# The end of a head attention in another order, and the small experts moved ahead of the large ones

## The chip, the cores and the metric

The program runs on all 8 cores of one Trainium2 chip. Each core computes two of the sixteen batches on its own; nothing is exchanged between cores. The time of a run is that of the slowest core, in device microseconds. Engines are named as in the profile: PE is TensorE (PEld its weight loads), ACT ScalarE, DVE VectorE, POOL GpSimd, SP the queue that loads the weights.

## What is computed

One decoder layer on x of 16 batches, 128 tokens and 256 features, cut to its frame:

```python
x = _layernorm(x + self_attention(x))          # stage A, 32 heads of 8
x = _layernorm(x + cross_attention(x, ctx))    # stages L and B: the head attention, fp8 rounding
x = _layernorm(x + ffn(x))                     # stage C: the experts
def ffn(x):
    w, sel = _routing(x, gate_w)               # the best 4 of 32, weights of sum 1
    cw_large = zeros(T, 32).at[rows, sel].add(w)
    cw_small = zeros(T, 16).at[rows, sel // 2].add(w)
    large = moe(x, Wg, Wu, Wd, cw_large)       # 32 experts, inner width 96
    small = moe(x, cWg, cWu, cWd, cw_small)    # 16 experts, inner width 128
    return large + 0.05 * small
def moe(x, Wg, Wu, Wd, cw):
    a = silu(x @ Wg[e]) * (x @ Wu[e]) * cw[:, e]
    return sum over e of a @ Wd[e]
```

## The kernel before

Every engine runs a list of instructions written out by hand, in order; between engines stand semaphores, so an engine that waits holds up all that is behind it in its list. Full precision is had by splitting an operand into a high and a low part and adding three products (high by high, low by high, high by low).

**Head attention (stage B).** The work is cut into 16 half units h = 0 to 15: four pairs of head groups, two batches, and for each the attention on the layer's own keys and the one on the context. The engines pass through them in a pipeline. For one half unit: PE turns the normalized queries and keys (`turn_q`, `turn_k`, into the banks `T_QP` and `T_KO`), ACT keeps them (`keep_qk`, L927 and L930), PE makes the scores (`scores`, L1144), DVE takes the maxima (`maxima`, L999), ACT the exponentials (`exps`, L937), DVE the reciprocals of their sums (`sums`, L1004), POOL scales the probabilities (`weights`, L863), PE turns them (`turn_p`, L1153), ACT keeps them (`keep_p`, L943), PE weighs the values (`weigh`, L1160), and DVE scales the result (`scaled`, L1009). Two half units make a unit, whose result DVE rounds to fp8 by `rounding_begins` (L644 to L646), `rounding_adds` (L1021) and `rounding_ends` (L1024); PE multiplies it by the output weights (`out_product`, L1175) and DVE adds it to the residual `xres` (`add_out`, L1029). The last two half units, 14 and 15, are written out behind the loop on each engine. Between them stands the start of the experts: `at_end` puts the layernorm of batch 0 (`enter_moments`, `enter_norm`, L177) into DVE's list, its turning into PE's, and the splitting of the first expert weights into ACT's. POOL splits the first expert weights too (L1319), once `enter_norm` is done.

**Experts (stage C).** All inner columns are cut into 40 tiles of 128: 24 of the 32 large experts (several experts meet in a tile), then 16 of the small ones, one each. For a tile t: SP loads its weights, ACT and POOL split them (L1339, L1319), PE makes gate and up products (`up`, 12 matmuls, L1529 to L1531), ACT the silu (L1366), DVE the product of both (`gate`, L1420). PE spreads the routing weights of the tile's columns by a product with a one-hot table (`weights`, one matmul, L1538, `sel` by `cwT`), DVE multiplies by them (`hidden`, L1470), ACT and DVE split the result (`hidden_high` L1379, L1472), and PE multiplies by the down weights (`down`, 6 matmuls, L1546 to L1548). All 40 tiles add up in the two PSUM banks `bank_out`, which begin with the residual (`keep_x`, L1555). The one-hot products need the routing, a chain of some twenty small DVE instructions, one turn on PE (`turn_weights`, L1512) and one copy on ACT. Until it is there, PE runs ahead with `up`; a tile's later steps follow three, then two, then one tile behind (`hidden_after`).

Of the kernel before, what the change touches and what calls it, by code (L numbers as in the profile page):

```python
# [782 lines left out]
def stage_b(nc, a, sem, sb, banks, xres, ident, e, a_done):  # L783
# [209 lines left out]
    def vector(dve, meanwhile, then, at_end):  # L993
# [81 lines left out]
        rounding_begins(UNITS - 1, 0)  # L1075
        at_end(dve, 1)
# [3 lines left out]
        rounding_begins(UNITS - 1, 1)  # L1080
        rounding_adds(UNITS - 1, 1)
# [161 lines left out]
def late_buffers(sb):  # L1243
# [3 lines left out]
    e.sel = sb("sel", [P, TILES * P], F32R)  # L1247
# [422 lines left out]
```

## Time and profile before

| what | value |
|---|---|
| time, median of 3 runs (lowest to highest) | 282.49 us (282.25 to 283.68) |
| the profiled execution: its time | 282.13 us |
| its span on the slowest core (core 6); the other cores | 280.3 us; 279.0 to 279.9 us |
| busy share of the span, PE / PEld / DVE / ACT / POOL | 87% / 75% / 68% / 67% / 59% |

The span runs from the first to the last instruction of a core; 1.8 us of the execution's time lie around it. The head attention ends and the experts begin at about 178 us of the span of core 6, whose rows are shown below.

### The profile page before, as it was taken

Reading aid. Unit: us, or ns where it says so; the run is one execution under the profiler, and the core shown is the slowest. Engines: PE = TensorE matmul, PEld = TensorE weight load, DVE = VectorE, ACT = ScalarE, POOL = GpSimd, SP = SyncE. Lnnn points to the kernel's source line nnn. Section 1 sums busy time; section 2 is a strip of 40 time slices with the busy share of each in tenths; the row PEclk is TensorE's granted clock in tenths of the full one; section 3 lists DMA queues with packets and bytes.
Section 4 is the critical chain, followed back from the end, with each engine's and each line's share of the span. In section 5 each row is a group of like instructions: output and inputs, shape, how many; then the busy total and the mean of one; then the engine's idle time right before and its main releaser. Section 6 shows DMA issues by size and latency. Waiting matters only on the chain.

```text
span 280.3 us, 5086 instructions; the slowest of 8 cores (279.0 to 280.3 us)
## 1 busy us (share of the span) xinstructions
PE 244.5 (87%) x1628; PEld 210.6 (75%) x1628; DVE 190.3 (68%) x558; ACT 188.7 (67%) x537; POOL 164.0 (59%) x202
## 2 busy tenths in 40 slices
PE   3869988868799899999997757989889999999992
PEld 1448555767678788879886634889889999999991
DVE  1678785888665789898898887465545555555554
ACT  1188985238999999999999654446555666666520
POOL 3086001623769775975656242938776988888822
PEclk9997999979999999999999975599999999999997
DMA  5712800290005999614004002363535675660001
GB/s 132 189 69 81 223 0 0 91 278 8 0 5 138 286 339 328 203 64 75 2 0 75 2 1 57 110 171 115 172 118 163 169 178 170 177 189 24 2 0 37
DMA packets 11147, 31.13 MB, mean 111 GB/s; under 512 B 2545, under 2 KB 4338, under 8 KB 10482
## 3 DMA queue, kind: packets, MB, share of 16 engines
q1 hardware_dynamic: 9280, 19.53, 24.2%
q0 software_dynamic: 1296, 11.01, 14.1%
q10 hardware_dynamic: 546, 0.27, 0.6%
q8 instruction: 13, 0.21, 0.3%
q14 instruction: 12, 0.10, 0.2%
HBM read 32.65 MB, written 0.26 MB: 117 GB/s over the span
## 4 chain that ended last, share of the span: by engine, by line
PE 39%; ACT 25%; DVE 22%; issue 5%; POOL 5%; DMA 1%; POOLq 0%; ACTq 0%; DVEq 0%
ACT sb_b_probs L937 6%; PE bank L1529 5%; PE bank L1531 5%; PE bank L1530 5%; ACT sb_probs L269 4%; ACT sb_normed L910 3%; PE bank L1546 3%; PE bank L1548 3%; PE bank L1547 3%; POOL sb_b_probs L863 3%; PE bank L1144 2%; PE bank L1538 2%; ACT sb_normed L917 1%; ACT sb_pT_h L276 1%; DVE sb_b_magic L645 1%
## 5 line engine op out<-in xcount | busy, mean ns | idle before, releaser
L1319 POOL TENSOR_TENSOR sb_e_wl<-sb_e_raw,sb_e_wh 128x768 fp32r<-128x768 f32 x40 | 74.5, 1871 | 21.0 <-ACT sb_e_wh L1339 19.9
L1529 PE MATMUL bank<-sb_x_h,sb_e_wh 128*128 128x256 f32 x160 | 45.5, 285 | 0.0
L1530 PE MATMUL bank<-sb_x_h,sb_e_wl 128*128 128x256 f32 x160 | 45.3, 283 | 0.0
L1531 PE MATMUL bank<-sb_x_l,sb_e_wh 128*128 128x256 f32 x160 | 45.2, 283 | 0.0
L1379 ACT ACTIVATE sb_e_hid_h<-bank 128x256 fp32r<-128x256 f32 x40 | 15.4, 385 | 36.5 <-DVE bank L1470 35.0
L1339 ACT ACTIVATE sb_e_wh<-sb_e_raw 128x768 fp32r<-128x768 f32 x40 | 33.3, 844 | 0.0
L1529 PEld LDWEIGHTS bank<-sb_x_h,sb_e_wh 128*128 128x128 f32 x160 | 30.8, 192 | 0.0
L1530 PEld LDWEIGHTS bank<-sb_x_h,sb_e_wl 128*128 128x128 f32 x160 | 30.7, 192 | 0.0
L1531 PEld LDWEIGHTS bank<-sb_x_l,sb_e_wh 128*128 128x128 f32 x160 | 30.7, 192 | 0.0
L1472 DVE TENSOR_TENSOR sb_e_hid_l<-bank,sb_e_hid_h 128x256 fp32r<-128x256 f32 x40 | 17.0, 425 | 19.5 <-ACT sb_e_hid_h L1379 19.5
L863 POOL TENSOR_TENSOR sb_b_probs<-sb_b_probs,sb_b_precip 128x256 f32<-128x256 f32 x32 | 21.1, 680 | 12.7 <-DVE sb_b_precip L1004 12.2
L937 ACT ACTIVATE sb_b_probs<-bank,sb_b_negmax 128x128 f32<-128x128 f32 x64 | 23.3, 410 | 4.2 <-DVE sb_b_negmax L999 4.1
L910 ACT ACTIVATE sb_normed<-bank,sb_b_nbias,sb_b_nrstd 128x128 f32<-128x128 f32 x64 | 25.1, 528 | 1.4 <-POOL sb_b_nbias L856 1.4
L1098 PE MATMUL bank<-sb_w,sb_xq_h 128*128 128x512 f32 (+1 forms) x64 | 22.8, 370 | 3.2 <-DVE sb_xq_l L770 3.1
L1470 DVE TENSOR_TENSOR bank<-sb_e_gated,bank 128x256 f32<-128x256 f32 x40 | 17.1, 428 | 11.9 <-PE bank L1538 11.9
L168 POOL TENSOR_SCALAR sb_ln_veps<-sb_ln_mv 128x1 f32<-128x1 f32 x8 | 1.9, 232 | 38.8 <-DVE sb_ln_mv L173 38.8
L1546 PE MATMUL bank<-sb_e_wh,sb_e_hid_h 128*128 128x256 f32 x80 | 22.8, 285 | 0.8 <-DVE sb_e_hid_l L1472 0.8
L1420 DVE TENSOR_TENSOR sb_e_gated<-sb_e_sg,bank 128x256 f32<-128x256 f32 x40 | 16.8, 421 | 8.8 <-ACT sb_e_sg L1366 4.7
L1548 PE MATMUL bank<-sb_e_wh,sb_e_hid_l 128*128 128x256 f32 x80 | 22.6, 283 | 0.0
L1547 PE MATMUL bank<-sb_e_wl,sb_e_hid_h 128*128 128x256 f32 x80 | 22.5, 282 | 0.0
L855 POOL TENSOR_TENSOR sb_b_nrstd<-sb_b_nvar,sb_b_minus_half 128x6 f32<-128x6 f32 x16 | 21.7, 1357 | 1.3
L1099 PE MATMUL bank<-sb_w,sb_xq_l 128*128 128x512 f32 (+1 forms) x64 | 21.2, 351 | 0.0
(199 smaller groups left out, 689.4 us busy)
## 6 DMA issues: line engine op xcount, KB each, us to landing
sb_e_raw<-w_tiles SPq DMA_DIRECT2D x40, 384.0 KB, 3.7
sb_w<-w_pairs POOLq DMA_DIRECT2D x4, 1536.0 KB, 8.6
sb_sel<-sel POOLq DMA_DIRECT2D x1, 2560.0 KB, 12.9
sb_wc_raw<-wc_pairs SPq DMA_DIRECT2D x4, 512.0 KB, 4.2
sb_wp<-wproj_pairs POOLq DMA_DIRECT2D x4, 512.0 KB, 8.0
sb_xT<-xT SPq DMA_DIRECT2D x1, 256.0 KB, 3.8
sb_w_o<-w_oT SPq DMA_DIRECT2D x1, 256.0 KB, 2.6
sb_xres<-x SPq DMA_DIRECT2D x1, 256.0 KB, 4.7
```

The costliest lines, as they stand in the source:

```text
L863: pool.tensor_tensor(probs[:, s, own], probs[:, s, own], ap_bcast(precip[:, s, own], 2, P), ALU.mult).then_inc(p_ready, 1)
L910: ins = act.activation(normed[:, s, i, :], bank_q[s][:, i * XD:(i + 1) * XD], ACT.Identity, bias=nbias[:, s, i:i + 1], scale=nrstd[:, s, i ...
L937: ins = act.activation(probs[:, s, i, :], bank_s[s][:, i * P:(i + 1) * P], ACT.Exp, bias=negmax[:, s, i:i + 1], accum_out=psum_[:, s, i:i ...
L1098: pe.matmul(out, e.x_h[:, b, kind, c, :], w8[gp % 2][:, c, cols], start=(c == 0), stop=False)
L1319: pool.tensor_tensor(w_l[k][:], e.raw[t % RAWS][:], w_h[k][:].bitcast(F32), ALU.subtract).then_inc(w_ready, 1)
L1339: act.activation(w_h[k][:], e.raw[t % RAWS][:], ACT.Copy).then_inc(w_high, 1)
L1529: pe.matmul(bank[:, 0:NT], w_h[k][:, col], e.x_h[:, c, :], start=(c == 0), stop=False)
L1530: pe.matmul(bank[:, 0:NT], w_l[k][:, col], e.x_h[:, c, :], start=False, stop=False)
L1531: mm = pe.matmul(bank[:, 0:NT], w_h[k][:, col], e.x_l[:, c, :], start=False, stop=(c == KC - 1))
L1546: pe.matmul(out, hid_h[p][:, own(b)], wd_h, start=False, stop=False)
L1547: pe.matmul(out, hid_h[p][:, own(b)], wd_l, start=False, stop=False)
L1548: mm = pe.matmul(out, hid_l[p][:, own(b)], wd_h, start=False, stop=(t == TILES - 1))
```

## The change

**The end of the head attention.** PE makes the scores of half unit 15 right behind the turning of its queries and keys, ahead of an output product and of the turning of probabilities 14. For that ACT puts `keep_qk(15)` between the second and the third head of the exponentials of 14, runs the exponentials of 15 behind them, and its first work for the experts comes last. DVE takes the maxima of 15 ahead of the reciprocals of 14, and `enter_norm` (`at_end(dve, 1)`) moves behind the last `rounding_begins`.

**The experts.** The 16 small tiles (`chunk`) come first. Since a small tile is one expert, its routing weight is one number per token: the tile's `gate` result goes unweighted through the split and the down product into a bank of its own (`bank_part`, two in turn), and DVE adds it to `xres` with the weight as a scalar per partition (`add_chunk`, two instructions a tile). These tiles have no one-hot product. The routing weights are turned only at step 8 for the large tiles, whose one-hot table is smaller. When the small tiles are done, `xres` is split into `sum_h` (ACT) and `sum_l` (DVE) and added to `bank_out` by four products with the identity (`join_sums`); `keep_x` is gone. The table on the host is rebuilt to match, and the identity is loaded a second time.

```diff
-        for H in range(HALVES + 1):
+        for H in range(HALVES - 2):
...
+        norm_q(HALVES - 1)
+        keep_p(HALVES - 3)
+        norm_k(HALVES - 1)
+        keep_v(HALVES - 1)
+        exps(HALVES - 2, range(XH))
+        keep_qk(HALVES - 1)
+        exps(HALVES - 2, range(XH, PH))
+        exps(HALVES - 1)
+        keep_p(HALVES - 2)
+        keep_p(HALVES - 1)
+        at_end(act)
...
         rounding_adds(UNITS - 3)
+        rounding_ends(UNITS - 3)
+        maxima(HALVES - 1)
         sums(HALVES - 2)
-        rounding_ends(UNITS - 3)
         rounding_begins(UNITS - 2)
+        sums(HALVES - 1)
         add_out(UNITS - 3)
         rounding_adds(UNITS - 2)
         rounding_ends(UNITS - 2)
-        maxima(HALVES - 1)
         scaled(HALVES - 2)
-        sums(HALVES - 1)
+        rounding_begins(UNITS - 1, 0)
         add_out(UNITS - 2)
         at_end(dve, 0)
-        rounding_begins(UNITS - 1, 0)
-        at_end(dve, 1)
         rounding_adds(UNITS - 1, 0)
         rounding_ends(UNITS - 1, 0)
         scaled(HALVES - 1)
         rounding_begins(UNITS - 1, 1)
+        at_end(dve, 1)
         rounding_adds(UNITS - 1, 1)
         rounding_ends(UNITS - 1, 1)
         at_end(dve, 2)
...
-        pe.wait_ge(k_kept, HALVES)
+        scores(HALVES - 1)
         out_product(UNITS - 3)
         turn_p(HALVES - 2)
-        scores(HALVES - 1)
         weigh(HALVES - 2)
+        turn_p(HALVES - 1)
         pe.wait_ge(y_used, UNITS - 2)
         out_product(UNITS - 2)
-        turn_p(HALVES - 1)
         weigh(HALVES - 1)
...
-    e.sel = sb("sel", [P, TILES * P], F32R)
+    e.sel = sb("sel", [P, E_TILES * P], F32R)
+    e.ident_r = sb("ident_r", [P, P], F32R)
+    e.sum_h, e.sum_l = sb("sum_h", [P, NB, D], F32R), sb("sum_l", [P, NB, D], F32R)
...
+    bank_part = (banks[3], banks[1])
...
+        pool.dma_start(e.ident_r[:], a["ident"]).then_inc(sel_loaded, 16)
...
+    ROUTED, TURNED, SUMMED, JOINED = 4, 8, NCH + 3, NCH + 6
+
+    def chunk(t):
+        return t < NCH
...
+        def keep_sums():
+            act.wait_ge(added, NB * NCH)
+            act.activation(e.sum_h[:], xres[:], ACT.Copy).then_inc(sum_high, 1)
+
+        for t in range(TILES + 1):
+            if chunk(t):
                 up(t)
-            for d in hidden_in[t]:
-                hidden_high(d)
-            if not early[t] and t < TILES:
-                up(t)
-            split_ahead(t)
+                split_ahead(t)
+                hidden_high(t)
+            else:
+                if t == NCH + 1:
+                    up(t)
+                if t > NCH:
+                    hidden_high(t - 1)
+                if NCH + 1 != t < TILES:
+                    up(t)
+                split_ahead(t)
+            if t == TURNED:
+                keep_weights()
+            if t == SUMMED:
+                keep_sums()
...
+            out = bank_hid[:, part(t)] if chunk(t) else gated[t % GATED][:]
+            dve.tensor_tensor(out, sg[t % 2][:], bank_u[t % 2][:, 0:NT], ALU.mult).then_inc(gated_ready, 1)
+
+        def low(d):
+            dve.wait_ge(h_high, d + 1)
+            dve.tensor_tensor(hid_l[d % 2][:], bank_hid[:, part(d)], hid_h[d % 2][:].bitcast(F32), ALU.subtract).then_inc(h_low, 1)
+
+        def add_chunk(d):
+            dve.wait_ge(tile_done, d + 1)
+            for b in range(NB):
+                x = xres[:, b, :]
+                if d >= 1:
+                    dve.wait_ge(added, NB * (d - 1) + b + 1)
+                dve.scalar_tensor_tensor(out=x, in0=bank_part[d % 2][:, b * D:(b + 1) * D], scalar=e.chunk_w[:, b, d:d + 1],
+                                         in1=x, op0=ALU.mult, op1=ALU.add).then_inc(added, 1)
...
+            link(dve.tensor_reduce(e.chunk_w[:], prob.rearrange("p b (c two) -> p b c two", two=NE // NCH), AX_X, ALU.add))
+            link(dve.tensor_scalar(e.chunk_w[:], e.chunk_w[:], CHUNK_SCALE, None, ALU.mult))
+
+        def stack_weights():
+            prob, high = route_psum["prob"], e.cw_stack[:, :, 0, :]
+            dve.memset(e.cw_stack[:, :, 2:, :], 0.0)
+            link(dve.tensor_copy(high.bitcast(F32R), prob))
+            dve.tensor_tensor(e.cw_stack[:, :, 1, :], prob, high, ALU.subtract).then_inc(stack_ready, 1)
+
+        def sums_low():
+            dve.wait_ge(sum_high, 1)
+            dve.tensor_tensor(e.sum_l[:], xres[:], e.sum_h[:].bitcast(F32), ALU.subtract).then_inc(sum_low, 1)
...
+        low(2)
+        add_chunk(0)
+        for t in range(3, TILES + 1):
+            if chunk(t):
                 gate(t)
-            for d in hidden_in[t]:
-                hidden(d)
-            if not early[t] and t < TILES:
-                gate(t)
+                if t >= ROUTED:
+                    add_chunk(t - 3)
+                low(t)
+            else:
+                if t - 3 < NCH:
+                    add_chunk(t - 3)
+                if t == NCH + 1:
+                    gate(t)
+                if t > NCH:
+                    hidden(t - 1)
+                if NCH + 1 != t < TILES:
+                    gate(t)
+            if t == ROUTED:
+                stack_weights()
+            if t == SUMMED:
+                sums_low()
...
+            n = t - NCH
+            if n == 0:
+                pe.wait_ge(cwT_kept, 1)
+                pe.wait_ge(sel_loaded, 32)
+                pe.wait_ge(added, NB * (NCH - 1))
+            else:
+                pe.wait_ge(hid_ready, n)
+            pe.matmul(bank_c[:, 0:NT], e.sel[:, n * P:(n + 1) * P], e.cwT[:], start=True, stop=True).then_inc(c_ready, 1)
...
+            if 2 <= t <= NCH:
+                pe.wait_ge(added, NB * (NCH if t == NCH else t - 1))
...
-        def keep_x(b):
-            pe.matmul(bank_out[b][:, 0:D], ident[:], xres[:, b, :], start=True, stop=False)
+        def join_sums():
+            pe.wait_ge(sum_low, 1)
+            for b in range(NB):
+                pe.matmul(bank_out[b][:, 0:D], e.ident_r[:], e.sum_h[:, b, :], start=False, stop=False)
+                pe.matmul(bank_out[b][:, 0:D], e.ident_r[:], e.sum_l[:, b, :], start=False, stop=False)
...
+            if t == TURNED:
+                turn_weights()
+            if t <= NCH + 1:
                 up(t)
-            for d in hidden_in[t]:
-                if d == 0:
-                    turn_weights()
-                weights(d)
-            if not early[t] and t < TILES:
+            if NCH < t <= TILES:
+                weights(t - 1)
+            if NCH + 1 < t < TILES:
                 up(t)
-            for d in summed_in[t]:
-                down(d)
+            if t >= 2:
+                down(t - 2)
+            if t == JOINED:
+                join_sums()
```

DVE's list at the last two half units, before: the reciprocals of 14, the rounding of unit 6, then the maxima (TENSOR_REDUCE) and reciprocals of 15.

```order
L1004 RECIPROCAL sb_b_precip<-sb_b_psum 128x4
L1024 TENSOR_TENSOR sb_b_catq<-sb_b_total,sb_b_magic 128x1024
L644 TENSOR_SCALAR sb_b_y<-sb_b_y 128x1024
L645 TENSOR_SCALAR sb_b_magic<-sb_b_y 128x1024
L646 TENSOR_SCALAR sb_b_magic<-sb_b_magic 128x1024
L1029 SCALAR_TENSOR_TENSOR sb_xres<-bank,sb_out_scale,sb_xres 128x256
L1021 TENSOR_TENSOR sb_b_total<-sb_b_y,sb_b_magic 128x1024
L1024 TENSOR_TENSOR sb_b_catq<-sb_b_total,sb_b_magic 128x1024
L999 TENSOR_REDUCE sb_b_negmax<-bank 128x4
```

The same place of the change, with the lines of the changed file (L1007 maxima, L1012 reciprocals, L1029 and L1032 the rounding's last two):

```order
L1032 TENSOR_TENSOR sb_b_catq<-sb_b_total,sb_b_magic 128x1024
L1007 TENSOR_REDUCE sb_b_negmax<-bank 128x4
L1012 RECIPROCAL sb_b_precip<-sb_b_psum 128x4
L644 TENSOR_SCALAR sb_b_y<-sb_b_y 128x1024
L645 TENSOR_SCALAR sb_b_magic<-sb_b_y 128x1024
L646 TENSOR_SCALAR sb_b_magic<-sb_b_magic 128x1024
L1012 RECIPROCAL sb_b_precip<-sb_b_psum 128x4
L1037 SCALAR_TENSOR_TENSOR sb_xres<-bank,sb_out_scale,sb_xres 128x256
```

The maxima of 15 have moved from behind the rounding of unit 6 to ahead of it, and ahead of the reciprocals of 14.

DVE's list where the experts' layernorm stands, before: L177 between the two parts of the rounding of the first half of unit 7.

```order
L646 TENSOR_SCALAR sb_b_magic<-sb_b_magic 128x512
L177 TENSOR_SCALAR sb_xres<-sb_xres,sb_ln_mv,sb_ln_rstd 128x256
L1021 TENSOR_TENSOR sb_b_total<-sb_b_y,sb_b_magic 128x512
L1024 TENSOR_TENSOR sb_b_catq<-sb_b_total,sb_b_magic 128x512
L1009 TENSOR_TENSOR sb_b_y<-bank,sb_smooth_r 128x512
```

And now, from the first half's last step on:

```order
L1032 TENSOR_TENSOR sb_b_catq<-sb_b_total,sb_b_magic 128x512
L1017 TENSOR_TENSOR sb_b_y<-bank,sb_smooth_r 128x512
L644 TENSOR_SCALAR sb_b_y<-sb_b_y 128x512
L645 TENSOR_SCALAR sb_b_magic<-sb_b_y 128x512
L646 TENSOR_SCALAR sb_b_magic<-sb_b_magic 128x512
L177 TENSOR_SCALAR sb_xres<-sb_xres,sb_ln_mv,sb_ln_rstd 128x256
L1029 TENSOR_TENSOR sb_b_total<-sb_b_y,sb_b_magic 128x512
L1032 TENSOR_TENSOR sb_b_catq<-sb_b_total,sb_b_magic 128x512
```

The layernorm has moved by one half: the same two instructions follow it, but those of the second half.

DVE's list of the change where the small tiles end (L1459 `add_chunk`, L1447 `gate`, L1517 `hidden`, L1451 its low part, L1507 the low part of the sums); before, this stretch held only L1420, L1470 and L1472 in turn:

```order
L1459 SCALAR_TENSOR_TENSOR sb_xres<-bank,sb_chunk_w,sb_xres 128x256 x2
L1517 TENSOR_TENSOR bank<-sb_e_gated,bank 128x256
L1451 TENSOR_TENSOR sb_e_hid_l<-bank,sb_e_hid_h 128x256
L1447 TENSOR_TENSOR sb_e_gated<-sb_e_sg,bank 128x256
L1517 TENSOR_TENSOR bank<-sb_e_gated,bank 128x256
L1451 TENSOR_TENSOR sb_e_hid_l<-bank,sb_e_hid_h 128x256
L1447 TENSOR_TENSOR sb_e_gated<-sb_e_sg,bank 128x256
L1507 TENSOR_TENSOR sb_sum_l<-sb_xres,sb_sum_h 128x512
L1517 TENSOR_TENSOR bank<-sb_e_gated,bank 128x256
```

`hidden` of tiles 17, 18 and 19 are the three L1517; the last one stands behind L1507.

## Rows read from the trace of the kernel before

**Rows 1.** The page: busy tenths of TensorE and its granted clock, 40 slices of the span
```profile
PE   3869988868799899999997757989889999999992
...
PEclk9997999979999999999999975599999999999997
```

**Rows 2.** Windows: us, busy us (x) of PE, PEld, DVE, ACT, POOL; clock, DMA, GB/s
```profile
165.00:170.00 5.00, 4.31 (x14) 2.59 (x14) 4.62 (x10) 1.77 (x4) 3.24 (x4) 0.50 0.00 0
182.00:190.00 8.00, 7.25 (x58) 6.66 (x58) 5.48 (x22) 2.93 (x7) 3.48 (x3) 1.00 0.60 159
190.00:200.00 10.00, 9.02 (x77) 8.81 (x76) 5.41 (x15) 5.96 (x13) 8.45 (x5) 1.00 0.49 140
200.00:210.00 10.00, 9.20 (x79) 8.99 (x77) 4.94 (x13) 5.79 (x13) 6.77 (x4) 1.00 0.45 139
210.00:220.00 10.00, 9.89 (x82) 9.69 (x83) 5.21 (x14) 6.04 (x14) 7.36 (x5) 1.00 0.51 155
```

**Rows 3.** Timeline, PE: start us, us, line, out<-in, [idle before <-releaser]: one-hot products
```profile
199.04 0.39 PE L1538 MATMUL bank<-sb_cwT,sb_sel 128*128 128x256 f32 x1 [0.98 <-DVE bank L1470]
...
209.91 0.39 PE L1538 MATMUL bank<-sb_cwT,sb_sel 128*128 128x256 f32 x1 [0.80 <-DVE bank L1470]
...
268.26 0.28 PE L1538 MATMUL bank<-sb_cwT,sb_sel 128*128 128x256 f32 x1
...
270.51 0.28 PE L1538 MATMUL bank<-sb_cwT,sb_sel 128*128 128x256 f32 x1
```

**Rows 4.** The page, costliest groups: busy us, mean ns of one, idle before, releaser
```profile
L1319 POOL TENSOR_TENSOR sb_e_wl<-sb_e_raw,sb_e_wh 128x768 fp32r<-128x768 f32 x40 | 74.5, 1871 | 21.0 <-ACT sb_e_wh L1339 19.9
...
L1379 ACT ACTIVATE sb_e_hid_h<-bank 128x256 fp32r<-128x256 f32 x40 | 15.4, 385 | 36.5 <-DVE bank L1470 35.0
...
L1339 ACT ACTIVATE sb_e_wh<-sb_e_raw 128x768 fp32r<-128x768 f32 x40 | 33.3, 844 | 0.0
...
L1472 DVE TENSOR_TENSOR sb_e_hid_l<-bank,sb_e_hid_h 128x256 fp32r<-128x256 f32 x40 | 17.0, 425 | 19.5 <-ACT sb_e_hid_h L1379 19.5
```

**Rows 5.** Lines by form, VectorE, 60 to 175 us: the nearest product-and-add
```profile
L1029 DVE SCALAR_TENSOR_TENSOR sb_xres<-bank,sb_out_scale,sb_xres 128x256 f32<-128x256 f32 x8 | 3.8, 480 | 1.6 <-PE bank L1175 1.6
```

**Rows 6.** Timeline, VectorE, end of the head attention
```profile
157.95 0.83 DVE L644 TENSOR_SCALAR sb_b_y<-sb_b_y 128x1024 bf16<-128x1024 bf16 x1
...
161.76 0.68 DVE L999 TENSOR_REDUCE sb_b_negmax<-bank 128x4 f32<-128x512 f32 x1
...
164.02 0.18 DVE L1004 RECIPROCAL sb_b_precip<-sb_b_psum 128x4 f32<-128x4 f32 x1 [0.98 <-ACT sb_b_probs L937]
...
166.48 0.41 DVE L177 TENSOR_SCALAR sb_xres<-sb_xres,sb_ln_mv,sb_ln_rstd 128x256 f32<-128x256 f32 x1 [0.21 <-POOL sb_ln_rstd L170]
...
167.26 1.94 DVE L1024 TENSOR_TENSOR sb_b_catq<-sb_b_total,sb_b_magic 128x512 bf16<-128x512 bf16 x1
...
171.28 0.42 DVE L1024 TENSOR_TENSOR sb_b_catq<-sb_b_total,sb_b_magic 128x512 bf16<-128x512 bf16 x1
```

**Rows 7.** Timeline, GpSimd, the same stretch
```profile
157.53 1.72 POOL L863 TENSOR_TENSOR sb_b_probs<-sb_b_probs,sb_b_precip 128x256 f32<-128x256 f32 x2 [4.08 <-DVE sb_b_precip L1004]
...
166.97 1.95 POOL L1319 TENSOR_TENSOR sb_e_wl<-sb_e_raw,sb_e_wh 128x768 fp32r<-128x768 f32 x1 [0.60 <-DVE sb_xres L177]
```

**Rows 8.** Timeline, ScalarE, the same stretch
```profile
155.67 0.37 ACT L937 ACTIVATE sb_b_probs<-bank,sb_b_negmax 128x128 f32<-128x128 f32 x1
...
156.37 0.37 ACT L937 ACTIVATE sb_b_probs<-bank,sb_b_negmax 128x128 f32<-128x128 f32 x1
...
157.72 0.58 ACT L930 ACTIVATE sb_kTb<-bank,sb_norm_b,sb_norm_w 128x256 f32<-128x256 f32 x1
```

**Rows 9.** Timeline, TensorE: the last scores
```profile
159.67 1.06 PE L1144 MATMUL bank<-sb_kTb,sb_qTb 128*128 128x128 f32 x8
```

**Rows 10.** Timeline, GpSimd and VectorE, start of the experts
```profile
180.87 3.73 POOL L1319 TENSOR_TENSOR sb_e_wl<-sb_e_raw,sb_e_wh 128x768 fp32r<-128x768 f32 x2
...
182.57 0.46 DVE L1444 TENSOR_TENSOR_SCAN bank<-sb_r_equal,sb_r_nabove,bank 128x32 f32<-128x32 f32 x2
```

More of the change, by code:

```diff
@@ L931, in keep_qk, with exps @@
                            bias=e.norm_b[:, 3 - s:4 - s], scale=e.norm_w[:, 3 - s:4 - s]).then_inc(k_kept, 1)
-        def exps(h):
+        def exps(h, heads=range(PH)):
             s = h % 2
             act.wait_ge(max_ready, h + 1)
-            for i in range(PH):
+            for i in heads:
                 ins = act.activation(probs[:, s, i, :], bank_s[s][:, i * P:(i + 1) * P], ACT.Exp,
                                      bias=negmax[:, s, i:i + 1], accum_out=psum_[:, s, i:i + 1])
-            ins.then_inc(exp_done, 1)
+            if heads[-1] == PH - 1:
+                ins.then_inc(exp_done, 1)
         def keep_p(h):
@@ L1234 @@
 NE, TOP, EH, NCH, CH = 32, 4, 96, 16, 128
+assert CH == P
 E_TILES = NE * EH // P
-TILES = E_TILES + NCH * CH // P
+TILES = NCH + E_TILES
 CHUNK_SCALE = 0.05
@@ L1300, in load_sel @@
         pool.dma_start(e.sel[:], a["sel"]).then_inc(sel_loaded, 16)
-    def hidden_after(t):
-        behind = 3 if t < 8 else 2 if t < 12 else 1
-        return min(max(t + 1 - behind, 0), TILES)
+        pool.dma_start(e.ident_r[:], a["ident"]).then_inc(sel_loaded, 16)
     STEPS = TILES + 2
-    early = [t < 13 for t in range(STEPS)]
-    hidden_in = [range(hidden_after(t - 1), hidden_after(t)) for t in range(STEPS)]
-    summed_in = [range(0)] + hidden_in[:-1]
+    ROUTED, TURNED, SUMMED, JOINED = 4, 8, NCH + 3, NCH + 6
+    def chunk(t):
+        return t < NCH
     def gpsimd(pool):
@@ L1372, in hidden_high @@
         def hidden_high(d):
-            if d == 0:
-                act.wait_ge(cwT_ready, 1)
-                act.activation(e.cwT[:], bank_w[:, 0:NT], ACT.Copy).then_inc(cwT_kept, 1)
-            act.wait_ge(hid_ready, d + 1)
+            if chunk(d):
+                act.wait_ge(gated_ready, d + 1)
+            else:
+                act.wait_ge(hid_ready, d - NCH + 1)
             if d >= 2:
@@ L1441, in route @@
             link(dve.tensor_reduce(nabove[:], above, AX_X, ALU.add))
+            low(0)
             for b in range(NB):
@@ L1450, in route @@
             link(dve.tensor_reduce(rowsum[:], prob, AX_X, ALU.add))
+            low(1)
             link(dve.reciprocal(rowsum[:], rowsum[:]))
@@ L1468, in hidden @@
             dve.wait_ge(gated_ready, d + 1)
-            dve.wait_ge(c_ready, d + 1)
+            dve.wait_ge(c_ready, d - NCH + 1)
             dve.tensor_tensor(bank_hid[:, part(d)], gated[d % GATED][:], bank_c[:, 0:NT], ALU.mult).then_inc(hid_ready, 1)
-            dve.wait_ge(h_high, d + 1)
-            dve.tensor_tensor(hid_l[d % 2][:], bank_hid[:, part(d)], hid_h[d % 2][:].bitcast(F32), ALU.subtract).then_inc(h_low, 1)
-        for t in range(STEPS):
-            if early[t] and t >= 3:
-                gate(t)
-            for d in hidden_in[t]:
-                hidden(d)
-            if not early[t] and t < TILES:
-                gate(t)
+            low(d)
+        low(2)
+        add_chunk(0)
+        for t in range(3, TILES + 1):
+            if chunk(t):
+                gate(t)
+                if t >= ROUTED:
[14 more added lines that the diff above has]
+                sums_low()
         for b in range(NB):
@@ L1632, in layout @@
     down = [np.asarray(inputs[f8 + n]).reshape(-1, P, D) for n in ("Wd", "cWd")]
-    out["w_tiles"] = np.concatenate([np.concatenate([tiles[0], tiles[2], down[0]], 2),
-                                     np.concatenate([tiles[1], tiles[3], down[1]], 2)])
+    out["w_tiles"] = np.concatenate([np.concatenate([tiles[1], tiles[3], down[1]], 2),
+                                     np.concatenate([tiles[0], tiles[2], down[0]], 2)])
     f = np.float32
```

65 lines of the change are left out of this document (22 added, 43 removed).

## The prediction, made before the changed kernel was run

> **What bounds the kernel now.** I read the page's strip of slices first, then windows of the last third, then the timelines of the engines. The strip [rows 1] (a slice is 280.3 / 40 = 7.0 us) shows PE full from about 210 us to the end, weakest in its slices from 147 to 175 us, at 8 tenths in three slices between 182 and 210, and its granted clock at half, 1.2 GHz, in the two slices from 168 to 182 us. So there are three stretches that the change touches.
>
> First the steady expert stage. At the end of the run two one-hot products stand 2.25 us apart, with no idle ahead of them [rows 3], and from 210 us PE is busy 9.89 of 10 us [rows 2]. A large tile is 19 matmuls (12 of `up`, one one-hot, 6 of `down`), so PE takes 2.25 / 19 = 0.1184 us for one. PE alone sets the time here; what ACT, DVE and POOL do is covered while it fits into 2.25 us.
>
> Second the start of the experts. PE is idle 0.75 us in 182 to 190, 0.98 in 190 to 200, 0.80 in 200 to 210 and 0.11 in 210 to 220 [rows 2]: 2.64 us. The two large pieces are the wait of the one-hot product at 199.04 and that at 209.91, both for `hidden` (L1470) of the tile ahead [rows 3], at the steps at which `hidden_after` lets the tiles follow more closely.
>
> Third the end of the head attention. DVE runs almost without a gap from the rounding of unit 6 (157.95) to the last `rounding_ends` (171.28 to 171.70); in it stand two waits of 0.98 and 0.21 us, and one L1024 of 1.94 us where its twin takes 0.42 [rows 6]. PE at half clock is busy there 4.31 of 5 us [rows 2], but what its next steps wait for is this list of DVE.
>
> **(a) The matmuls.** 16 one-hot products go and four join products of the same size come: 12 fewer, 12 x 0.1184 = **-1.42 us**. The full-row table and `keep_x` add nothing: `keep_x` stood where PE waits for the layernorm of batch 1 anyway.
>
> **(b) The waits of PE at the start.** Small tiles need no routing weights before `down`, so the 2.64 us are open to be won: **-2.64**. The bounds are 0 and 2.64. I take all of it, since a small step has a short chain: `gate` writes PSUM, ACT copies it (0.385), DVE subtracts (0.425) [rows 4], and `down` follows two steps behind.
>
> That holds if a small step stays PE's. PE: 18 x 0.1184 = 2.13 us. DVE: `gate` 0.42 and `low` 0.42 (as L1472 [rows 4]), and two additions, whose nearest row is L1029, the same operation and shape, 0.48 each [rows 5]: 1.80 us. ACT: split 0.84, hidden copy 0.39 [rows 4], silu about the same 0.38: 1.61. POOL: 1.87 [rows 4]. PE stays longest, with 0.33 us of room ahead of DVE. Without that room the additions cost whatever is above 2.13 in each of some 16 steps.
>
> One instruction type could break this: L1024 took 1.94 us, starting at 167.26, beside POOL's L1319 from 166.97 [rows 6, 7]; it has two SBUF inputs. L1472, with one input in PSUM, stays at 0.425 on the mean over all 40 tiles, while POOL's L1319 is running most of the time [rows 4]. The scans at 182.57, with PSUM, SBUF and a pointer, took 0.46 for two beside POOL's L1319 [rows 10]. So I price `add_chunk` (PSUM, SBUF and a pointer) unblocked. The Trainium skill, page "SBUF — State Buffer", section "Who interferes with whom", says that a DVE instruction with two SBUF inputs and a GpSimd instruction that reads SBUF exclude each other, the later one waiting in full, and that a DVE instruction with at most one SBUF input doesn't contend. By that rule, and these rows agree, the additions go free and only `sums_low` pays; the sum would be the one given here.
>
> **(c) New waits: +2.2 us.** At the start the chunk steps need `add_chunk` of two steps before for the bank: 0 to 1.1 us, since routing now stands ahead of the first addition on DVE; I take 0.1. At steps 17 and 18 a one-hot product waits for `hidden` of one tile before, as now at 199.04 and 209.91 (0.98 and 0.80 [rows 3]), but only one tile deep: between 0 and 0.98 each; I take 0.25 for that and 0.25 for the `down` of tile 16, which waits for the last `add_chunk`.
>
> At step 19 DVE's list holds `sums_low`, with two SBUF inputs of 128x512, ahead of `hidden(19)`. ACT splits tile 22, then copies the sums (0.84 for 768 columns, so 0.56 for 512 [rows 4]). POOL's L1319 of tile 22 begins as the split ends and lasts 1.87 [rows 4], so it is under way when `sums_low` wants to begin and holds it 1.87 - 0.56 = 1.3 us, as L1024 was held 1.94 - 0.42 = 1.5 [rows 6]. `hidden(19)` is late by that and by `sums_low`'s own length, and the one-hot product of tile 20 waits on it: 0.25 without the hold, 0.25 + 1.3 = about 1.6 with it. Bounds 0 and 2.6. In all 0.1 + 0.25 + 0.25 + 1.6 = 2.2.
>
> The second load of the identity is one more issue on POOL long before the tail; POOL waits 4.08 us before 157.53 [rows 7], which absorbs it: 0.
>
> **(d) The end of the head attention: +0.06 us.** ACT now keeps the keys of 15 ahead of two heads of the exponentials, which start 0.70 us apart [rows 8]; the key copy that ended at 157.72 + 0.58 = 158.30 ends 0.7 us earlier. The scores of 15, which ended at 159.67 + 1.06 = 160.73 [rows 9] behind an output product and a turn, can end at about 158.75, and DVE takes the maxima at 158.80 instead of 161.76 [rows 6]: 2.96 us earlier. But DVE's list isn't shortened by that: what stood before the maxima now stands behind it. From the maxima to the end of the list were 171.70 - 161.76 = 9.94 us; without the waits of 0.98 and 0.21 8.75; with the rounding and addition that move behind it, 161.76 - 157.95 = 3.81, 12.56; with 0.4 for POOL's weights of 15 (1.72 for two heads' groups [rows 7]) beside two-input roundings, 12.96. 158.80 + 12.96 = 171.76 against 171.70. The hold of L1024 doesn't go, it moves: behind `enter_norm`, which releases POOL's L1319, stand the same two instructions of the second half. Of this term the bounds are -1.5 (hold avoided) and +0.8 (the hold comes at the path's end, where nothing covers it).
>
> **The sum.** -1.42 - 2.64 + 2.2 + 0.06 = -1.80 us. The profiled execution is 282.13 (span 280.3 and 1.8 around it), so 280.33; the median of the runs lies 0.36 above that execution, so **280.7 us**. What a measurement of this kernel tells from no change is 0.5%: below 281.08 is faster, above 283.90 slower.
>
> **The rivals.**
> *The join is free* (0.20): POOL is ahead or `sums_low` falls between two of its instructions, and the waits of (c) at step 19 go down to the 0.25 of an unheld step: 280.7 - 1.3 = 279.4. For it: a hold needs the two to meet, and POOL is idle 21.0 us over its 40 L1319, mostly waiting for ACT [rows 4]. Against it: exactly that waiting lines POOL's start up with ACT's split, just ahead of the copy.
> *The tail gets shorter* (0.11): the hold of 1.5 us misses the rounding, since L1319 begins after it, or PE at the higher clock takes the tail faster: 280.7 - 1.5 = 279.2. For it: the hold hangs on the order of instructions some 0.3 us apart [rows 6, 7].
> *Nothing that can be measured* (0.15): the chunk start takes its full 1.1 (1.0 above what I took) and the tail 0.8 more, less the 0.5 of steps 17 and 18, which may be too high: 280.7 + 1.3 = 282.0.
> *The additions on DVE are the bound* (0.12), the opposite sign: `add_chunk` is held by POOL after all (it reads `xres` and the weight from SBUF, and writes SBUF). POOL is under way 1.87 of 2.13 us; a hold is half of 1.87, 0.94, in a step: DVE 1.80 + 0.94 = 2.74, 0.61 above PE, 16 steps 9.8 us: 290.5. It decides from 0.33 us of waiting in a step. Against it stand the scans [rows 10].
> The forecast has 0.42, its own range 280.0 to 281.5.
>
> **Range and chances.** The forecast with the three rivals nearby reaches from 278.8 to 282.8, with 0.4 us of unsure bounds at the lower end and 0.8 at the upper; the additions' rival lies outside, and about 0.08 of the others' ends: 0.8 inside. Faster: two thirds of the forecast (0.28), the free join 0.20, the short tail 0.11: 0.59. Same: 0.14 of the forecast and 0.13 of the third rival: 0.27. Slower: 0.12 and 0.02: 0.14.
>
> **What would show it.** Right: small tiles 2.13 us apart on PE; no PE idle over 0.3 us between 182 and 220; two additions near 0.48; the low part of the sums about 2 us long and a PE wait over 1 us before the one-hot product next to it; the maxima of 15 some 3 us nearer to the exponentials of 14, with the last rounding's end as late as before, and a 1.9 us `rounding_ends` in the second half. Wrong: additions above 0.65 us, small tiles more than 2.2 us apart, or a PE start of `up(0)` moved by more than 1 us either way.

## The result, and the profile after

The changed kernel takes 279.12 us (median of 4 runs, 278.52 to 279.20) against 282.71 us for the kernel before (4 runs, 282.25 to 283.68); the ratio of the runs is 0.9859, 95% interval 0.984 to 0.9877 (the quotient of the medians is 0.9873). That is 1.3 to 1.4% faster. The time lies inside the range of the prediction (278.8 to 282.8), but below the forecast's own range (280.0 to 281.5), and the gain is twice the 1.8 us that the sum gave. So the question is which terms were sized wrongly. In some executions the cores of one die run at a lower granted clock; two of those in this study (`pad16` once at 299.17 us, the kernel before once at 291.87) are left out of the ratios.

The slowest core of the profiled execution is now core 5, with a span of 277.3 us (275.5 to 277.3 over the cores; before 279.0 to 280.3). The page's strips of PE and its clock, to be read against [rows 1]:

```profile
PE   2778988868798899999998763699999989999991
...
PEclk9989999999999999999999997579999999999998
```

PE is full from the slice at 180 us on, where it was from 210 us on before, and has one weaker slice at 222 to 229 us. The windows of core 5 (columns as in [rows 2]) say the same in microseconds:

```profile
180.00:190.00 10.00, 10.00 (x73) 10.00 (x73) 8.11 (x31) 5.93 (x12) 6.31 (x5) 0.82 0.61 158
190.00:200.00 10.00, 10.00 (x86) 10.00 (x86) 7.72 (x22) 7.05 (x16) 8.68 (x5) 1.00 0.60 166
200.00:210.00 10.00, 10.00 (x86) 10.00 (x85) 7.27 (x19) 7.11 (x15) 8.66 (x6) 1.00 0.67 190
210.00:220.00 10.00, 9.91 (x83) 9.63 (x81) 7.65 (x21) 5.70 (x12) 7.33 (x5) 1.00 0.71 183
220.00:230.00 10.00, 9.13 (x76) 8.88 (x75) 7.00 (x14) 6.37 (x14) 7.20 (x5) 1.00 0.45 135
```

The small tiles fill PE without a gap: 86 matmuls in 10 us, where the two stretches of before from 190 to 210 us had 77 and 79 [rows 2]. What is left is the wait at the change to the large tiles. PE there (start, length, line, idle time and its releaser; the rows on either side of two waits):

```profile
217.96 0.28 PE L1613 MATMUL bank<-sb_e_wh,sb_e_hid_l 128*128 128x256 f32 x1
218.33 0.39 PE L1601 MATMUL bank<-sb_cwT,sb_sel 128*128 128x256 f32 x1
...
225.26 0.28 PE L1613 MATMUL bank<-sb_e_wh,sb_e_hid_l 128*128 128x256 f32 x1
226.41 0.38 PE L1601 MATMUL bank<-sb_cwT,sb_sel 128*128 128x256 f32 x1 [0.87 <-DVE bank L1517]
```

The second is the one-hot product of tile 20. Its row says 0.87 us idle, but between the two starts lie 1.15 us where 0.118 is the pace: 1.03 us are lost. The same holds of the waits in [rows 3]: these are the products ahead of them, and the stretch around the first use of the routing weights, in the kernel before.

```profile
185.49 0.28 PE L1531 MATMUL bank<-sb_x_l,sb_e_wh 128*128 128x256 f32 x1
186.04 0.44 PE L1512 MATMUL bank<-sb_ident,sb_cw_stack 128*128 128x128 f32 x2 [0.28 <-DVE sb_cw_stack L1459]
186.96 0.39 PE L1538 MATMUL bank<-sb_cwT,sb_sel 128*128 128x256 f32 x1 [0.47 <-ACT sb_cwT L1375]
...
197.78 0.28 PE L1538 MATMUL bank<-sb_cwT,sb_sel 128*128 128x256 f32 x1
...
208.83 0.28 PE L1538 MATMUL bank<-sb_cwT,sb_sel 128*128 128x256 f32 x1
```

From 197.78 to 199.04 are 1.26 us, so 1.14 lost where the idle column says 0.98; from 208.83 to 209.91 1.08, so 0.96 and not 0.80. A matmul's row is drawn 0.28 us long while the next can start 0.118 us after it, so an idle time counted from a row's end leaves 0.16 us of each wait out.

VectorE's list, a steady small tile and then the place of the sums, answers to [rows 4, 5]; GpSimd and ScalarE beside it:

```profile
206.81 0.43 DVE L1447 TENSOR_TENSOR bank<-sb_e_sg,bank 128x256 f32<-128x256 f32 x1 [0.58 <-PE bank L1589]
207.15 0.87 DVE L1459 SCALAR_TENSOR_TENSOR sb_xres<-bank,sb_chunk_w,sb_xres 128x256 f32<-128x256 f32 x2
207.95 0.42 DVE L1451 TENSOR_TENSOR sb_e_hid_l<-bank,sb_e_hid_h 128x256 fp32r<-128x256 f32 x1
208.96 0.43 DVE L1447 TENSOR_TENSOR bank<-sb_e_sg,bank 128x256 f32<-128x256 f32 x1 [0.58 <-PE bank L1589]
...
223.92 2.10 DVE L1507 TENSOR_TENSOR sb_sum_l<-sb_xres,sb_sum_h 128x512 fp32r<-128x512 f32 x1 [0.77 <-ACT sb_sum_h L1396]
225.94 0.41 DVE L1517 TENSOR_TENSOR bank<-sb_e_gated,bank 128x256 f32<-128x256 f32 x1
```

```profile
221.77 3.69 POOL L1328 TENSOR_TENSOR sb_e_wl<-sb_e_raw,sb_e_wh 128x768 fp32r<-128x768 f32 x2 [0.41 <-ACT sb_e_wh L1348]
```

```profile
223.26 0.62 ACT L1396 ACTIVATE sb_sum_h<-sb_xres 128x512 fp32r<-128x512 f32 x1
```

A small tile takes 208.96 - 206.81 = 2.15 us, and DVE idles 0.58 us in it. Two additions take 0.87 us, and nothing holds them, though L1328 runs beside most of them. `sums_low` does wait: it takes 2.10 us, of which 1.54 lie ahead of GpSimd's end at 221.77 + 3.69 = 225.46 and 0.56 behind it, its own work.

The end of the head attention, DVE and GpSimd, answers to [rows 6, 7]:

```profile
158.57 0.69 DVE L1007 TENSOR_REDUCE sb_b_negmax<-bank 128x4 f32<-128x512 f32 x1 [0.90 <-PE bank L1152]
...
166.76 0.42 DVE L1032 TENSOR_TENSOR sb_b_catq<-sb_b_total,sb_b_magic 128x512 bf16<-128x512 bf16 x1
...
169.59 1.93 DVE L1032 TENSOR_TENSOR sb_b_catq<-sb_b_total,sb_b_magic 128x512 bf16<-128x512 bf16 x1
```

```profile
169.30 1.93 POOL L1328 TENSOR_TENSOR sb_e_wl<-sb_e_raw,sb_e_wh 128x768 fp32r<-128x768 f32 x1 [1.68 <-DVE sb_xres L177]
```

The maxima of 15 come 3 us sooner, the list ends no sooner, and the hold has moved to the second half.

Cores reach this place at different times, so I count from one event of the same core, the start of the maxima of half unit 14, to the end of the last rounding and to the start of `up(0)`; and from `up(0)` to the last `down` I split the time between the starts of matmuls into the pace (0.1184 us each), what matmuls lose while the granted clock is at half (0.2133 us from start to start there), waits (a gap of over 0.13 us beyond the pace at its clock), and the rest, mostly delays of about 0.1 us of the matmuls just behind a wait. Means over eight cores, worked out from the timelines:

| us | before | after |
|---|---|---|
| maxima of 14 to the end of the last rounding | 16.77 | 17.00 |
| maxima of 14 to `up(0)` | 23.25 (23.08 to 23.52) | 23.75 (23.60 to 24.64) |
| `up(0)` to the last `down` | 97.36 | 93.47 |
| of it waits | 4.43 | 2.37 |
| of it lost at half clock | 2.03 | 1.87 |
| of it shorter gaps | 0.80 | 0.55 |
| matmuls in it | 761 | 749 |

The expert stage gains 3.9 us: 1.42 by 12 matmuls, 2.06 by waits, 0.25 by shorter gaps, 0.16 by the clock. The tail loses 0.5 on the mean.

### The profile page after: what moved, and what is told of

Its sections match the earlier page's. It is cut to its first block, busy times and chain, and to the rows that moved or that the text cites. A ratio compares the mean times of both kernels' runs of the same rounds, so it can differ in the third digit from the quotient of the medians.

```text
span 277.3 us, 5091 instructions; the slowest of 8 cores (275.5 to 277.3 us)
## 1 busy us (share of the span) xinstructions
PE 237.6 (86%) x1612; PEld 206.1 (74%) x1612; DVE 198.0 (71%) x576; ACT 190.5 (69%) x538; POOL 164.5 (59%) x203
## 4 chain that ended last, share of the span: by engine, by line
PE 41%; ACT 27%; DVE 22%; issue 4%; POOL 4%; DMA 1%; POOLq 0%; ACTq 0%; DVEq 0%
PE bank L1587 7%; PE bank L1589 7%; PE bank L1588 7%; ACT sb_b_probs L937 6%; ACT sb_probs L269 4%; ACT sb_normed L910 4%; PE bank L1611 3%; PE bank L1613 3%; PE bank L1612 3%; ACT sb_normed L917 2%; ACT sb_pT_h L276 2%; ACT sb_qTb L927 2%; PE bank L1152 2%; DVE sb_b_st L985 2%; DVE sb_b_magic L646 2%
## 5 line engine op out<-in xcount | busy, mean ns | idle before, releaser
L1328 POOL TENSOR_TENSOR sb_e_wl<-sb_e_raw,sb_e_wh 128x768 fp32r<-128x768 f32 x40 | 74.3, 1866 | 19.4 <-ACT sb_e_wh L1348 17.2
L1587 PE MATMUL bank<-sb_x_h,sb_e_wh 128*128 128x256 f32 x160 | 46.1, 288 | 0.0
L1388 ACT ACTIVATE sb_e_hid_h<-bank 128x256 fp32r<-128x256 f32 x40 | 15.4, 386 | 31.2 <-DVE bank L1517 23.4
L1587 PEld LDWEIGHTS bank<-sb_x_h,sb_e_wh 128*128 128x128 f32 x160 | 31.4, 196 | 0.0
L1451 DVE TENSOR_TENSOR sb_e_hid_l<-bank,sb_e_hid_h 128x256 fp32r<-128x256 f32 x40 | 17.0, 424 | 11.5 <-ACT sb_e_hid_h L1388 11.3
L1106 PE MATMUL bank<-sb_w,sb_xq_h 128*128 128x512 f32 (+1 forms) x64 | 21.9, 358 | 3.2 <-DVE sb_xq_l L770 3.2
L1107 PE MATMUL bank<-sb_w,sb_xq_l 128*128 128x512 f32 (+1 forms) x64 | 20.2, 338 | 0.0
L269 ACT ACTIVATE sb_probs<-bank,sb_smax 128x128 f32<-128x128 f32 x64 | 18.4, 393 | 1.9 <-DVE sb_smax L416 1.9
L1168 PE MATMUL bank<-sb_b_pT,sb_vv 128*128 128x256 f32 x64 | 17.3, 393 | 1.7 <-ACT sb_b_pT L944 1.7
```

Of the source, the lines that this page charges most:

```text
L269: ins = act.activation(probs[n % 4][:, g, :], bank_s[n % 2][:, g * P:(g + 1) * P], ACT.Exp, bias=smax[n % 2][:, g:g + 1])
L1106: pe.matmul(out, e.x_h[:, b, kind, c, :], w8[gp % 2][:, c, cols], start=(c == 0), stop=False)
L1328: pool.tensor_tensor(w_l[k][:], e.raw[t % RAWS][:], w_h[k][:].bitcast(F32), ALU.subtract).then_inc(w_ready, 1)
L1587: pe.matmul(bank[:, 0:NT], w_h[k][:, col], e.x_h[:, c, :], start=(c == 0), stop=False)
```

## The experiments

All ratios are to runs of the kernel before, taken on the same chip beside those of the kernel in question.

**The tail alone, the experts alone.** The first kernel has the diff's pieces of the head attention, the second those of the experts.

> The kernel before with only the new order of the end of the head attention. Theory 1 (all of the gain is made in the expert stage): DVE's list from the maxima of half unit 14 to the last rounding stays at 16.9 us (16.76 before), up(0) starts 0.1 to 0.5 us later after these maxima, time +0.1 to +0.5 us, that is 282.8 to 283.2. Theory 2 (the new order gives the part of the gain that I didn't forecast): 1 to 2 us faster, 281 to 282.

> The kernel before with only the new order of the experts; the end of the head attention as before. Theory 1: 12 matmuls fewer (1.42 us) and 2.2 us less waiting between the starts of PE's matmuls, so 3.6 us faster, and 0.1 to 0.5 more since the tail isn't reordered: 278.6 to 279.1. Theory 2: 1.8 to 2.2 us faster, as in the sum of the prediction, 280.5 to 280.9.

Measured: the tail alone 282.92 against 282.93 us, ratio 1.0001 (0.9982 to 1.0019); the experts alone 279.28, 0.9869 (0.9834 to 0.9904). From the maxima of 14 to `up(0)` the tail alone takes 23.85 us on the mean, the experts alone 23.41. The experts alone come 0.2 us above theory 1's range and 1.2 below theory 2's. So the whole gain is made by the experts, and theory 2 falls. The reordered tail is worth nothing that the time can show.

**The subtraction of the sums on another engine.**

```diff
+            if t == SUMMED + AHEAD:
+                sums_low(pool)
...
-            if t == SUMMED:
-                sums_low()
```

> The changed kernel with the low part of the sums made by GpSimd, behind its low part of tile 22, instead of by VectorE; nothing else. Theory 1 (the hold of this subtraction by GpSimd is what keeps the one-hot product of tile 20 waiting): the 1.03 us gap ahead of that product falls below 0.3 us, time 0.7 to 1.0 us below the changed kernel, 278.1 to 278.4. Theory 2 (tile 20 waits for its own chain one tile deep, as in the kernel before): the gap stays at 0.8 us or more and the time is the same within 0.2 us.

GpSimd and PE of its slowest core, core 1, at the product of tile 20:

```profile
225.22 1.28 POOL L1332 TENSOR_TENSOR sb_sum_l<-sb_xres,sb_sum_h 128x512 fp32r<-128x512 f32 x1
```

```profile
225.06 0.28 PE L1613 MATMUL bank<-sb_e_wh,sb_e_hid_l 128*128 128x256 f32 x1
225.17 0.28 PE L1601 MATMUL bank<-sb_cwT,sb_sel 128*128 128x256 f32 x1
```

The gap is gone entirely (0.11 us from start to start), and the waits of the stage fall from 2.37 to 1.35 us on the mean of the cores: the held subtraction was worth 1.0 us, and tile 20 waits for nothing else. The edit takes the subtraction's own length off VectorE's list along with the hold. That the hold alone made the wait is an estimate from the rows: without its 1.54 us the product of tile 20 would have been free 0.5 us before PE came to it. Time 278.93 us, 0.9846 (0.9813 to 0.9879), above the 278.1 to 278.4 of theory 1: the 1.0 us of the trace is only a tendency in the time, whose interval is wider.

**GpSimd held back until the last rounding.**

```diff
-        pool.wait_ge(x_normed, 1)
+        pool.wait_ge(B.cat_ready, B.units + 1)
         split_low(0)
```

> The changed kernel with GpSimd's first low part of the expert weights held until the last rounding has ended; nothing else. Theory 1 (the last rounding is held up by GpSimd and stands on the path that sets the end): that instruction takes 0.42 us instead of 1.93, up(0) starts 1.4 to 1.5 us earlier after the maxima of half unit 14, time 277.6. Theory 2 (GpSimd is late next: the low parts of the first tiles, or the root of the layernorm of batch 1 behind them, take the place of the hold): up(0) or PE's wait for tile 1 moves back, 278.6 to 279.6.

DVE and GpSimd of its slowest core, core 2:

```profile
170.26 0.42 DVE L1032 TENSOR_TENSOR sb_b_catq<-sb_b_total,sb_b_magic 128x512 bf16<-128x512 bf16 x1
```

```profile
170.76 1.84 POOL L1329 TENSOR_TENSOR sb_e_wl<-sb_e_raw,sb_e_wh 128x768 fp32r<-128x768 f32 x1 [2.47 <-DVE sb_b_catq L1032]
```

The rounding takes 0.42 us, the way to `up(0)` 22.15 us on the mean instead of 23.75, and the time is 277.89 us, 0.982 (0.979 to 0.9851): theory 1. Nothing of GpSimd is late next here, with PE at half clock in the first tiles; at full clock it is, as shown further down. The cores differ more than before, 21.68 to 22.68. On cores 3 and 4 PE's granted clock fell to half 13.2 us after the maxima, where the others fell at 15.4 or later, and the output product and the turning take up to 1 us longer; core 2 was at half for a stretch from 7.3 us on and had lost its 1 us before the last rounding.

**Both edits.** 

> The changed kernel with both edits: the low part of the sums on GpSimd and GpSimd's first low part held until the last rounding has ended. Theory 1 (the two holds are separate places, both on the path): gaps add, 1.05 us less waiting in the expert stage and 1.5 us less from the maxima of half unit 14 to up(0); beside pool_late's 277.9, 276.9. Theory 2 (the end is set by the slowest of eight cores, whose lateness comes from before the tail, and hides most of the second gain): 277.4 to 278.0.

Measured 276.74 us, 0.978 (0.9764 to 0.9795). The waits are 1.33 us and the way to `up(0)` is 22.35 (23.5 on two cores whose clock fell early), so the two gains add, as theory 1 has it.

**PE kept busy at the end of the head attention.** On top of both edits, products of the identity fill PE's waits; 48 in the first kernel, 24 in the second, whose diff this is.

```diff
         out_product(UNITS - 3)
+        keep_busy(T_QP, 3)
...
         weigh(HALVES - 1)
+        keep_busy(T_QP, 14)
         at_end(pe)
...
+            keep_busy(4)
             turn_x(pe, b)
+            keep_busy(3)
```

> The kernel called both, with 48 products of the identity with itself put into TensorE's waits at the end of the head attention and at the start of the experts; their results are overwritten and not used. Theory 1 (TensorE's half clock at up(0) follows from its waits before): the granted clock stays at full through the first expert tiles, the 2.2 us that these lose at half clock vanish, and products on the path ahead of up(0) get shorter: 2.0 to 3.0 us below both, about 274.5. Theory 2 (the clock falls for another reason, or the added products delay what TensorE is waited for): same as both within 0.5 us, or above.

> As fill, with half as many added products (24), so that they end before TensorE is wanted again. Theory 1 (in fill the added products took 6.4 us of a wait of 3.6 us and gave back there what the full clock won): the clock still stays at full, the turning of batch 0 starts within 0.5 us of its layernorm, from the maxima of half unit 14 to up(0) 21.3 to 21.7 us instead of 23.2, time 274.6 to 275.2. Theory 2 (half as many don't hold the clock): half clock back at up(0), time as both, 276.7.

The clock's strip of the page with 24 products, and PE of core 5 between the last `weigh` and the turning of batch 0, then at the start of its third tile:

```profile
PEclk9999999989999999999999999899999999999998
```

```profile
165.12 3.29 PE L1175 MATMUL bank<-sb_ident 128*128 128x128 f32 x28
168.93 0.44 PE L1558 MATMUL bank<-sb_ident,sb_xres 128*128 128x128 f32 x2 [0.52 <-DVE sb_xres L177]
...
177.92 0.28 PE L1596 MATMUL bank<-sb_x_l,sb_e_wh 128*128 128x256 f32 x1
178.50 0.36 PE L1594 MATMUL bank<-sb_x_h,sb_e_wh 128*128 128x256 f32 x1 [0.29 <-POOL sb_e_wl L1331]
```

One such product shows as two rows, so the 28 of the first kernel here were 56, 6.4 us long, and made PE late: `up(0)` 23.19 us after the maxima of 14, 276.35 us, 0.9779 (0.9761 to 0.9796). The clock held, as theory 1 has it, but the gain went into the delay of theory 2. Half as many fit: 20.8 us on every core, 0.5 sooner than expected, and 274.18 us, 0.9702 (0.9683 to 0.972), the fastest kernel of this study, 1.6% below the changed one by the ratios, 1.8% by the medians. All eight cores came to `up(0)` at full clock, and seven kept it; core 7 fell to half right there.

The full clock gives back less than the half clock had cost. Against both edits alone, the matmuls of the stage lose 1.7 us less to the clock on the mean, but the stage is only 0.9 us shorter (91.48 for 92.36): PE is now ahead of GpSimd's low parts and waits for them, 0.46 us from start to start in the rows above, and waits and shorter gaps grow by 0.8 us. Core 7 shows the same from the other side: its matmuls lost 1.5 us at half clock, and its stage is 0.5 us longer than the others'.

**What holds a VectorE instruction.** One more subtraction of 128x256 in each of the steps 4 to 15, its result unused; `in0` stands for `x_h` in SBUF, or `bank_hid` in PSUM, and the edit's semaphores are left out here.

```diff
                 low(t)
+                if t >= ROUTED:
+                    dve.tensor_tensor(gated[t % GATED][:], in0, e.x_l[:, 0, :].bitcast(F32), ALU.subtract)
```

> The changed kernel with one more VectorE subtraction of 128x256 in each of the steps 4 to 15, with both inputs in SBUF and a result that isn't used. Theory 1 (two SBUF inputs are held up by GpSimd's low parts): its mean is over 0.8 us, VectorE's step exceeds PE's 2.13 us, small tiles come 2.3 us apart or more, time 2 to 10 us above the changed kernel. Theory 2 (no hold): its mean is 0.42, VectorE's step 1.74 + 0.42 = 2.16 us, time the same within 0.5 us.

> As extra_sbuf, but the first input of the added subtraction is in PSUM. Theory 1 (one SBUF input isn't held up): mean 0.42 us, small tiles 2.13 to 2.2 us apart, time within 0.7 us of the changed kernel. Theory 2 (what costs is the length of VectorE's list, not the kind of input): as extra_sbuf.

The groups of that line on core 5, 188 to 216 us, first with SBUF, then with PSUM:

```profile
L1534 DVE TENSOR_TENSOR sb_e_gated<-sb_x_h,sb_x_l 128x256 f32<-128x256 f32 x12 | 9.7, 804 | 0.0
```

```profile
L1534 DVE TENSOR_TENSOR sb_e_gated<-bank,sb_x_l 128x256 f32<-128x256 f32 x12 | 5.0, 414 | 0.0
```

804 against 414 ns: with a second SBUF input the instruction is held up. Times 280.32 us, 0.9918 (0.9898 to 0.9938), and 279.61, 0.9881 (0.9868 to 0.9895). The price was below my lowest figure: waits rose by 0.8 us and the time by 1.2, not by 2 or more; with the input in PSUM waits didn't rise (2.33 us). The steps of VectorE's list became 2.21, 2.31 and 2.37 us long on core 5, then again 2.14, with the subtraction steady at 0.77 us: the list had moved against GpSimd's until the hold and its other instructions, 1.37 us, just fitted into a step.

**The pace of the small tiles.** A 13th product in `up`, overwritten by the next:

```diff
+                if m == 0 and chunk(t):
+                    pe.matmul(bank[:, 0:NT], w_h[k][:, 0:P], e.x_h[:, 0, :], start=True, stop=True)
```

> The changed kernel with one more product of 128x256 in each of the 16 small tiles (overwritten by the next), so that a small tile has 19 again. Theory 1 (PE sets the pace of the small tiles): 16 x 0.118 = 1.9 us more, 281.0, and small tiles 2.25 us apart. Theory 2 (another engine sets it): the same time within 0.5 us.

```profile
205.43 0.28 PE L1586 MATMUL bank<-sb_x_h,sb_e_wh 128*128 128x256 f32 x1
...
207.68 0.28 PE L1586 MATMUL bank<-sb_x_h,sb_e_wh 128*128 128x256 f32 x1
```

The added products of two tiles of core 5 are 2.25 us apart, as [rows 3] had it. Time 281.55 us, 0.9953 (0.9934 to 0.9971): 2.4 us above the changed kernel where 1.9 were expected, within what the two intervals allow. PE sets the pace.

**The waits of the kernel before, without its change of depth.**

```diff
-        behind = 3 if t < 8 else 2 if t < 12 else 1
-        return min(max(t + 1 - behind, 0), TILES)
+        return min(max(t + 1 - 3, 0), TILES)
```

> The kernel before with every tile's later steps three tiles behind to the end, instead of three, two, then one. Theory 1 (the waits at 199.04 and 209.91 come from following more closely, and each costs the whole gap between the starts of PE's matmuls beyond 0.118): 1.14 + 0.97 + 0.27 = 2.4 us of gaps vanish there. At the end three tiles are left with 7 matmuls a step, 0.83 us, against a chain of some 1.4 us, so 1.0 to 1.8 us come back; time 281.3 to 282.3. Theory 2 (each costs what the idle column says): 1.8 us vanish, 282.0 to 283.0. Theory 3 (they are waits for the routing weights or for first tile weights, whatever the depth): the gaps stay or move, 283 to 284.

All three gaps at the changes of depth are gone, those of the routing weights (at 186 us) stay, so theory 3 falls. At the end, core 5:

```profile
269.32 0.39 PE L1545 MATMUL bank<-sb_e_wh,sb_e_hid_h 128*128 128x256 f32 x1 [0.49 <-DVE sb_e_hid_l L1471]
...
271.87 0.38 PE L1545 MATMUL bank<-sb_e_wh,sb_e_hid_h 128*128 128x256 f32 x1 [0.24 <-DVE sb_e_hid_l L1471]
...
273.10 0.39 PE L1545 MATMUL bank<-sb_e_wh,sb_e_hid_h 128*128 128x256 f32 x1 [0.25 <-DVE sb_e_hid_l L1471]
```

There 2.1 us of waits stand where 0.9 stood. Waits fall by 1.13 us on the mean, near 2.4 less 1.2, which agrees with theory 1 and not with the idle column's 1.8 less 1.2 = 0.6. The time, 280.89 us, 0.9934 (0.9917 to 0.995), is 2.0 us lower, and below all that I expected; the stage from `up(0)` is 1.6 us shorter, a part of it since the step came down from 2.25 to 2.24 us.

## Why the prediction was half right

It had the sign, the place and the mechanism of each term, and the signs that it named came out: small tiles 2.14 us apart, additions of 0.44 us, a low part of the sums of 2.10 us and a wait of 1.03 us behind it, the hold moved in the tail. It missed the sizes of two terms, (b) and (c), by 0.8 us each and in the same direction, and of the tail by 0.4 in the other.

- **(a) -1.42**: right. 749 matmuls for 761, small tiles at 18 matmuls, and 16 products put back cost about what they should.
- **(b) -2.64 was a step that failed.** The waits were the right ones and all of them went, but I took their size from PE's busy time in the windows. Between starts they were, on the same core 6, 0.43 and 0.63 for the routing weights (the second counted from the second of the two turns, at 186.21), 1.14, 0.96 and 0.27 at the changes of depth: 3.43 us. 0.8 us of gain were left out, 0.16 for each of five waits.
- **(c) +2.2 was the other**; measured 1.40 by starts: nothing at the start of the small tiles, 0.26 and 0.11 at the first large ones, 1.03 at tile 20. The hold itself was 1.54 us against 1.3, and `sums_pool` shows that the held subtraction is what tile 20 waits for. But the 0.25 that I laid under it as the usual wait of a step is not there: without the subtraction the gap is zero. And 0.5 us of the hold found PE still at work, where I had passed all of it on. The Trainium skill, page "SBUF — State Buffer", section "Who interferes with whom", says that a VectorE instruction with two SBUF inputs contends with a GpSimd instruction that reads SBUF, and that one with at most one SBUF input, outside the 2-port modes, doesn't. All that was measured agrees: additions 0.44 each, 414 ns with one SBUF input and 804 with two.
- **(d) +0.06**: right in its mechanism and for DVE's list, 0.4 too low for the way to `up(0)`. The maxima came 3 us sooner, the list's end 0.1 us later (16.87 us after the maxima of 14 on seven cores, against 16.77), and the 1.93 us hold moved to the second half. What I had read on core 6 alone is that PE was at half clock there anyway; on the five cores of before that had the full clock for a while, the way to `up(0)` grew by 0.5. On core 7 of the changed kernel, at half clock for a stretch 7.5 us after the maxima, list and way are 1 us longer still.
- **No term for the clock.** Its 0.16 us are within what cores differ by (1.2 to 2.5 us in one execution).

So the sum should have been -1.42 - 3.43 + 1.40 = -3.45 in the stage, where 3.9 were measured, 0.4 of it shorter gaps and the clock's part. In the mean of spans 3.1 us are left, since the tail takes 0.5 and the maxima of 14 happened to come 0.25 later. The medians show 3.6 us, the ratio 4.0: the profiled execution of before, 282.13, was 0.6 to 0.8 us below the medians of its later runs (282.71 to 282.93), and that of after wasn't. In which core and where these 0.6 us lie in slower executions wasn't settled; the time is that of the latest of eight cores, and the maxima of 14 begin anywhere between 152.9 and 155.9 us in the profiles of this study.

Of the rivals, the free join (279.4) has the number nearest to the result, but not its cause: the hold was there. The additions as the bound fell clear, with 0.58 us of idle time in each small step; in `extra_sbuf` one held instruction in each of 12 steps cost about 1 us in all, far from the 9.8 of that rival, though two held additions a step were not tried. The shorter tail didn't come by itself: `pool_late` had to move GpSimd for it.

## What to carry to other kernels

Size a wait of TensorE by the starts of the matmuls on either side less the steady pace; the idle column missed 0.16 us of each wait here, and five such parts were a term. A list that is reordered to bring one instruction forward gains nothing while the same instructions stand on the path to its end; look for the one that is held, and for who holds it, and move that. What a hold by another engine costs depends on who is waiting behind it: here one of 1.5 us on the path cost all of it, one of 1.5 us with PE still at work cost 1.0, and one in each of 12 steps shifted the lists until they fitted and cost about 1 us in all. And before a clock is won back, look for the engine that is next: here half of what the matmuls gained went into new waits, the longest of them for GpSimd.

## What the runs showed of the chip that I hadn't expected

PE's granted clock at the start of the experts depended on its waits before: with 24 products of no use in them, all eight cores came to `up(0)` at 2.4 GHz, seven kept it, and the way from the maxima of 14 to `up(0)` fell from 22.35 to 20.8 us with both edits in place; the stage behind it became 0.9 us shorter. A VectorE list under a periodic hold settled against GpSimd's within three steps (2.21, 2.31, 2.37, then 2.14 us).
